# Scores and turned maxima round three PSUM banks, batch 0 rows copied inside SBUF, and an earlier turn back

**Trace summary.** How to read it: one execution, slowest core, us unless ns; L and a number is a source line. 1 busy time by engine, 2 the same in 40 slices (tenths; PEclk the granted TensorE clock), 3 DMA queues, 4 the chain that set the end, 5 groups by cost and what they waited for, 6 DMA issues and landing times.

```text
span 517.6 us, 7888 instructions
## 1 busy us (share of the span) xinstructions
PE 493.6 (95%) x2876; PEld 306.6 (59%) x2876; DVE 304.9 (59%) x549; ACT 263.9 (51%) x418; POOL 176.0 (34%) x196
## 2 busy tenths in 40 slices
PE   8989999999999999999969999999999999999992
PEld 7645523333323233334445367599999999999991
DVE  3755779999998989994554796233333333333321
ACT  2654277777777777776524303114444444444430
POOL 4500168772311111111000003004656665556642
PEclk9999999999999999999979999999999999999997
DMA  7796007776752555311022002122334443343432
GB/s 246 232 238 188 2 7 213 216 187 196 191 129 63 154 153 155 90 35 28 25 81 83 2 0 71 53 81 52 62 62 64 64 66 64 63 72 62 62 41 30
DMA packets 35860, 50.25 MB, mean 97 GB/s; under 512 B 6032, under 2 KB 28176, under 8 KB 35824
## 3 DMA queue, kind: packets, MB, share of 16 engines
q1 hardware_dynamic: 20512, 27.73, 19.8%
q0 software_dynamic: 7488, 10.23, 12.6%
q10 hardware_dynamic: 7824, 11.81, 7.1%
HBM read 33.69 MB, written 15.86 MB: 96 GB/s over the span
## 4 chain that ended last, share of the span: by engine, by line
PE 73%; DMA 13%; DVE 6%; issue 2%; ACT 2%; SPq 2%; POOLq 1%; POOL 0%; DVEq 0%
PE ps L1084 59%; PE ps L1170 11%; DMA out<-unit_region 10%; DVE neg_max L796 3%; DMA x_sb<-in_x 2%; PE ps L1414 1%; DMA unit_region<-qk_parts 1%; DVE rows L853 1%; SPq L343 1%; PE ps L1162 1%; ACT ctx_region L655 1%; PE ps L1299 1%; SPq L357 0%; DVE up_region L780 0%; POOLq L85 0%
## 5 line engine op out<-in xcount | busy, mean ns | idle before, releaser
L796 DVE TENSOR_REDUCE neg_max<-ps 128x2 f32<-128x1024 f32 x128 | 151.7, 1210 | 28.7 <-PE ps L1084 28.3
L655 ACT ACTIVATE ctx_region<-ps 128x512 f32<-128x512 f32 x256 | 139.7, 595 | 52.6 <-PE ps L1084 52.5
L1084 PE MATMUL ps<-unit_region 96*128 96x512 bf16 (+1 forms) x512 | 131.5, 382 | 4.0 <-DMA unit_region<-qk_parts 2.2
L1084 PEld LDWEIGHTS ps<-unit_region 96*128 96x128 bf16 (+1 forms) x512 | 47.0, 97 | 113.3 <-ACT ctx_region L655 73.2
L1084 PE MATMUL ps<-unit_region,ctx_region 128*128 128x128 f32 (+1 forms) x968 | 113.8, 274 | 0.0
L1084 PEld LDWEIGHTS ps<-unit_region,ctx_region 128*128 128x128 f32 (+1 forms) x968 | 110.5, 189 | 0.6 <-issue 0.3
L547 POOL DMA_INDIRECT out<-unit_region x39 | 61.7, 1582 | 55.8 <-DMA out<-unit_region 50.9
L520 POOL DMA_INDIRECT unit_region<-x_rows,unit_region x39 | 38.6, 989 | 117.7 <-DVE unit_region L1038 80.6
L1084 PE MATMUL ps<-dn_region,unit_region 128*128 (+1 forms) x330 | 78.2, 379 | 0.0
L713 ACT COPY ctx_region<-up_region 128x1536 f32 x39 | 57.3, 1472 | 34.7 <-PE ps L1084 33.7
L1059 DVE TENSOR_TENSOR unit_region<-unit_region,ps 128x384 f32<-128x384 f32 x39 | 21.6, 553 | 83.5 <-ACT unit_region L730 64.1
(11 more groups left out here) (151 smaller groups left out, 389.5 us busy)
## 6 DMA issues: line engine op xcount, KB each, us to landing
up_region<-in_w_upT ACTq DMA_DIRECT2D x9, 768.0 KB, 4.5
qk_parts<-up_region SPq DMA_DIRECT2D x32, 192.0 KB, 3.4
unit_region<-qk_parts SPq DMA_DIRECT2D x32, 192.0 KB, 4.2
unit_region<-qk_parts SPq DMA_DIRECT2D x32, 128.0 KB, 4.3
dn_region<-in_w_downT ACTq DMA_DIRECT2D x9, 384.0 KB, 5.2
ctx_region<-in_ctxT SPq DMA_DIRECT2D x4, 512.0 KB, 11.2
unit_region<-qk_parts SPq DMA_DIRECT2D x32, 64.0 KB, 4.4
x_rows<-rows SPq DMA_DIRECT2D x4, 512.0 KB, 3.8
```

What stands on the lines that cost most here:

```text
L655: nc.scalar.activation(probs[:, k % 8, :], bank(4 + k % 2), ACT.Exp).then_inc(exp_done, 1)
L796: nc.vector.tensor_reduce(neg_max[:, s, 2 * p:2 * p + 2], bank(2 * (p % 2), 2), AX.X, ALU.max, negate=True).then_inc(max_done, 1)
L1084: return nc.tensor.matmul(o_, w, m, start=start, stop=stop)
```

**Old kernel.**

| | before |
|---|---|
| time, median of 3 | 517.62 us |
| the profiled execution: its own time, its span | 520.69 us, 517.6 us |
| TensorE (PE) busy | 493.6 us (95%) |
| VectorE (DVE) busy | 304.9 us (59%) |
| ScalarE (ACT) busy | 263.9 us (51%) |
| one reduction of a pair of maxima on VectorE (mean) | 1210 ns |
| one exponential on ScalarE (mean) | 595 ns |
| 68 to 92 us: PE, DVE, ACT busy of 24.00 us | 24.00, 21.14, 18.02 |
| 92 to 116 us: PE, DVE, ACT busy of 24.00 us | 23.75, 21.85, 17.97 |
| 31.4 to 41 us: PE busy of 9.60 us, granted clock | 7.41, 0.82 |

**Task.**

```python
q = (layernorm(x) @ W_q), k, v = ctx @ W_kv                  # 16 heads of 16
attn = softmax(einsum('bhqd,bhkd->bhqk', q, k) * 16 ** -0.5)
x = x + tanh(g_xattn) * (einsum('bhqk,bhkd->bhqd', attn, v) @ W_proj + b_proj)
xf = layernorm(x)
w, e = top_k(xf @ gate_w.T, 2); w = softmax(w)               # 2 of 8 experts
y = sum over the chosen of w * (silu(xf @ wg[e].T) * (xf @ wu[e].T)) @ w_down[e].T
x = x + tanh(g_ffn) * (y + shared expert of the same form)
```

**Patch.** Three things. Scores and the turned maxima share the three banks 4, 5 and 7 in turn (the scores ahead of the first turn only 4 and 5), so a score mostly waits for the exponential of the score three uses back; ScalarE copies the turned maxima after the fifth exponential of a slot, not the sixth. The rows of batch 0 go by 48 DMAs of 64 KB from the parts in SBUF straight to the units in SBUF, not through DRAM. VectorE turns an even slot's finished output back behind the fourth pair of maxima, not the seventh.

```diff
@@ -56,9 +56,28 @@
 
 QK_ORDER = [(a, b) for b in range(B) for a in (1, 0)]
 QK_OUTS = H // 4
-PARTS_SENT = {1: (0, 1), 5: (2,), 9: (3,)}
+PARTS_SENT = {1: (1,), 5: (2,), 9: (3,)}
 UP_AT = (1, 2, 3, 5, 6, 7, 9, 10, 11)
 DOWN_AT = (13, 14, 15, 5, 6, 9, 10, 11, 1)
+SCORE_BANKS = (4, 5, 7)
+TURN_MAX = 3
+TURNED = -1
+
+
+def bank_uses():
+
+    order = [(u, k) for u in range(UNITS) for k in (*range(TURN_MAX + 1), TURNED, *range(TURN_MAX + 1, TB * HG))
+             if (u, k) != (UNITS - 1, TURNED)]
+    first = len(SCORE_BANKS) - 1
+    home, ahead, last = {}, {}, {}
+    for n, use in enumerate(order):
+        home[use] = SCORE_BANKS[n % first if n <= TURN_MAX else (n - TURN_MAX - 1 + first) % len(SCORE_BANKS)]
+        ahead[use] = last.get(home[use])
+        last[home[use]] = use
+    return home, ahead
+
+
+SCORE_HOME, SCORE_AHEAD = bank_uses()
 WHOLE_ORDER = [(1, 2), (1, 3), (0, 2), (0, 3)]
 SPLIT_ORDER = [(1, 2), (0, 2), (1, 3), (0, 3)]
 K_PARTS, Q_PARTS = sum(K_RUNS, ()), sum(Q_RUNS, ())
...
+COPIES = len(K_PARTS) + len(Q_PARTS)
 
 PLACE, TILE, WEIGHT = 0, 1, 2
 VALUES = 5
...
-    qk_parts = nc.dram_tensor("qk_parts", (2, B, NG, 3, HD * HG, T), BF16, kind="Internal").ap()
+    qk_parts = nc.dram_tensor("qk_parts", (2, B - 1, NG, 3, HD * HG, T), BF16, kind="Internal").ap()
     x_rows = nc.dram_tensor("x_rows", (N, D), F32, kind="Internal").ap()
 
     x_dram = x.rearrange("b (t p) d -> p (b t) d", p=P)
...
@@ -338,10 +358,16 @@
                 row = 0
                 for run in runs:
                     n = len(run)
-                    src = qk_parts[a, bass.ds(b, 1), g, 0:n, :, :].rearrange("a j (d h) n -> (a j d) (h n)", h=HG)
+                    src = qk_parts[a, bass.ds(b - 1, 1), g, 0:n, :, :].rearrange("a j (d h) n -> (a j d) (h n)", h=HG)
                     to = dst[row:row + n * HD, g, :, :].rearrange("p h n -> p (h n)")
                     sp.dma_start(to, src).then_inc(unit_in[g], 16)
                     row += n * HD
+
+            def copy_rows(g, a, dst, order):
+                half = P // 2 * (g % 2)
+                for i, j in enumerate(order):
+                    sp.dma_start(dst[i * HD:(i + 1) * HD, g, :, :], parts[half:half + P // 2, 0, a, j, g // 2, :]
+                                 ).then_inc(unit_in[g], 16)
 
...
             def send_max(u, g):
                 sp.wait_ge(nm_split, u + 1)
@@ -369,16 +395,15 @@
                     dst = q_unit[KROWS + j:KROWS + j + 1, g, :, :].rearrange("a h (t n) -> a (h t) n", n=P)
                     sp.dma_start(dst, nm_parts[:, j, :]).then_inc(nm_in[g], 16)
 
-            send_k(0)
-            send_q(0)
-            sp.wait_ge(k_out[0], 16 * QK_OUTS)
+            sp.wait_ge(low_done, QK_ORDER.index((1, 0)) + 1)
             for g in range(2):
-                load_rows(0, g, 1, k_unit, K_RUNS)
-            sp.wait_ge(q_out[0], 16 * QK_OUTS)
+                copy_rows(g, 1, k_unit, K_PARTS)
+            sp.wait_ge(low_done, QK_ORDER.index((0, 0)) + 1)
             for g in range(2):
-                load_rows(0, g, 0, q_unit, Q_RUNS)
+                copy_rows(g, 0, q_unit, Q_PARTS)
             for g in range(2, NG):
-                load_unit(0, g)
+                copy_rows(g, 1, k_unit, K_PARTS)
+                copy_rows(g, 0, q_unit, Q_PARTS)
             send_k(1)
             send_q(1)
             send_max(0, 0)
...
@@ -644,7 +669,7 @@
                 if not isinstance(u, int) or u >= 1:
                     act.wait_ge(nm_split, u)
                 act.wait_ge(nmT_ps, u + 1)
-                nc.scalar.copy(nmT[:, :], bank(7)[0:HG * TB, 0:P]).then_inc(nmT_sb, 1)
+                nc.scalar.copy(nmT[:, :], bank(SCORE_HOME[u - 1, TURNED])[0:HG * TB, 0:P]).then_inc(nmT_sb, 1)
 
             def exp_slot(u, g, first=False, more_max=True):
                 for k in range(TB * HG):
@@ -652,17 +677,19 @@
                     if k % HG == 0 and not (first and kt < 2):
                         act.wait_ge(pv_done, u * TB + kt - 1)
                     act.wait_ge(score_ps, u * TB * HG + k + 1)
-                    nc.scalar.activation(probs[:, k % 8, :], bank(4 + k % 2), ACT.Exp).then_inc(exp_done, 1)
-                    if k == 5 and more_max:
+                    nc.scalar.activation(probs[:, k % 8, :], bank(SCORE_HOME[u, k]), ACT.Exp).then_inc(exp_done, 1)
+                    if k == 4 and more_max:
                         copy_max(u + 1)
 
             exp_slot(0, 0, first=True)
 
+            for g in range(NG):
+                act.wait_ge(unit_in[g], 16 * COPIES)
...
@@ -864,7 +891,7 @@
                 put_beside(u - 1)
                 for p in range(2, 8):
                     max_pair(u + 2, p, u % 2)
-                    if p == 6 and u % 2 == 0:
+                    if p == 3 and u % 2 == 0:
                         turn_back(u - 1)
 
             for u in range(1, UNITS - 2):
@@ -1159,7 +1186,7 @@
 
             def turn_max(w, s):
                 pe.wait_ge(max_done, 8 * w + 8)
-                nc.tensor.transpose(bank(0 if isinstance(w, int) and w == 0 else 7)[:, 0:P], neg_max[:, s, :],
+                nc.tensor.transpose(bank(SCORE_HOME[w - 1, TURNED] if w else 0)[:, 0:P], neg_max[:, s, :],
                                     ident[:, :]).then_inc(nmT_ps, 1)
 
             def pv(u, s, kt, first=False):
@@ -1172,18 +1199,26 @@
                                             skip_group_check=True)
                 last.then_inc(pv_done, 1)
 
+            def bank_read(u, k):
+                ahead = SCORE_AHEAD[u, k]
+                if ahead is None:
+                    return
+                if ahead[1] == TURNED:
+                    pe.wait_ge(nmT_sb, ahead[0] + 2)
+                else:
+                    pe.wait_ge(exp_done, ahead[0] * TB * HG + ahead[1] + 1)
+
             def slot(u, bu, r, first=False, more_max=True, more_turn=True, also=lambda k: None):
 
                 s, w = r % NG, (r + 2) % NG
                 if more_max:
-                    pe.wait_ge(unit_in[w], 16 * LOADS * (bu + (r + 2) // NG + 1))
+                    pe.wait_ge(unit_in[w], 16 * (COPIES + LOADS * (bu + (r + 2) // NG)))
                 pe.wait_ge(nm_in[s], 16 * MROWS * (bu + r // NG + 1))
                 pe.wait_ge(v_done, u // NG + 1)
                 for k in range(TB * HG):
                     kt, h = k // HG, k % HG
-                    if not (first and k < 2):
-                        pe.wait_ge(exp_done, u * TB * HG + k - 1)
-                    mm(bank(4 + k % 2), k_unit[0:KROWS + MROWS, s, h, kt * P:(kt + 1) * P],
+                    bank_read(u, k)
+                    mm(bank(SCORE_HOME[u, k]), k_unit[0:KROWS + MROWS, s, h, kt * P:(kt + 1) * P],
                        q_unit[0:KROWS + MROWS, s, h, :]).then_inc(score_ps, 1)
                     if k == 1 and not first:
                         pv(u - 1, (r - 1) % NG, TB - 1)
@@ -1194,17 +1229,13 @@
                             max_tile(u + 2, kt * HG + i, w, lambda p: True)
                     if k == TURN_MAX and more_turn:
                         if first:
-                            pe.wait_ge(nmT_sb, 1)
                             pe.wait_ge(whole_sb, len(WHOLE_ORDER))
-                        else:
-                            pe.wait_ge(nmT_sb, u + 1)
+                        bank_read(u, TURNED)
                         turn_max(u + 1, (r + 1) % 2)
                     if more_max and h == HG - 1:
                         for i in range(2, HG):
                             max_tile(u + 2, kt * HG + i, w, lambda p: True)
                     also(k)
-
-            TURN_MAX = 3
 
             for b in range(2):
                 project_k(b, 0)
@@ -1217,7 +1248,7 @@
 
             def first_pair(w, p):
                 if p == 0:
-                    pe.wait_ge(unit_in[w], 16 * LOADS)
+                    pe.wait_ge(unit_in[w], 16 * COPIES)
                     if w == 0:
                         pe.wait_ge(rowsT_sb, 2)
                         pe.wait_ge(const_step, 3)
```

More of the change, by code:

```diff
@@ L275, in build @@
         split_step, split_done = sem("split_step"), sem("split_done")
-        k_out = [sem(f"k_out{b}") for b in range(B)]
-        q_out = [sem(f"q_out{b}") for b in range(B)]
+        k_out = [sem(f"k_out{b}") for b in range(1, B)]
+        q_out = [sem(f"q_out{b}") for b in range(1, B)]
         unit_in = [sem(f"unit_in{s}") for s in range(4)]
@@ L356, in send_parts @@
                     half = P // 2 * (g % 2)
-                    sp.dma_start(qk_parts[a, b, g, :, :, :].rearrange("j r n -> r j n"),
+                    sp.dma_start(qk_parts[a, b - 1, g, :, :, :].rearrange("j r n -> r j n"),
                                  parts[half:half + P // 2, b, a, :, g // 2, :]).then_inc(done, 16)
             def send_k(b):
-                send_parts(1, b, k_out[b])
+                send_parts(1, b, k_out[b - 1])
             def send_q(b):
-                send_parts(0, b, q_out[b])
+                send_parts(0, b, q_out[b - 1])
             def send_max(u, g):
```

(10 more changed lines are left out.)

**Forecast.** TensorE was taken to set the time, in the opening, in the attention slots and behind them. The terms 3 + 2 + 3.9 make 8.9 us less, so 508.7 us, between 505 and 512.5.

**Effect.** Change in run time: -1.6%.

The kernel after takes 509.19 us (median of 4 runs, 508.2 to 510.55), the kernel before 517.58 us (median of 4, 516.82 to 518.4). The ratio is 0.9836, with a 95% interval of 0.9813 to 0.986: 8.4 us less. The two profiled executions have spans of 517.6 and 507.3 us, which is 10.3 us apart. The profiled execution of the kernel before was a slow one: 520.69 us by the measure of the medians, where the profiled one after took 509.08 us.

The account below looks back on a forecast made before the run.

Parts of the forecast that it names:

- a third PSUM bank: Attention slots: removes the second score's wait for the exponential two scores back; 0.2 us a slot, 3 us in all.
- the earlier turn back: Even attention slots: the late turn back costs 0.5 us in six slots; moved into a gap, 0.35 us each, 2 us.
- the opening: Before the first pair of maxima: 2.19 us of waiting for rows through DRAM plus 1.7 us of slow clock, 3.9 us.
- a slow clock: Opening, behind the wait for rows: TensorE runs at a clock of 0.82 over that stretch, counted as 1.7 us.
- the 0.09 us per key tile: Attention slots: eight matmuls of about 0.21 us from the load at 107.56 would end some 0.09 us sooner.
- VectorE would give part of the gain back: Attention slots: VectorE's work already fills 21.85 of 24 us, so the third bank was counted at 0.2 us a slot.
- The slower outcome: Opening: small copies cost about 1 us each to issue, VectorE holds slots at old length; about 521 us; slower: chance 0.03.

**Why the prediction was right.**

508.7 us was predicted, and 509.19 us measured, inside the range. The sum had three terms: 3 us for a third PSUM bank, 2 us for the earlier turn back of a slot's output on VectorE, 3.9 us for the opening. The mechanism of the first two held, though each was built of parts of the wrong size. The third was too large in its second half, a slow clock.

**The main cause.** The gain of 8.4 us is the sum of three parts which hardly touch each other. Each was run alone, against the kernel before with one check of bounds on GpSimd added, which all these runs have and which took 516.9 us: the third bank for scores and turned maxima took 514.06 us (2.8 less), the turn back behind the fourth pair 514.17 us (2.7 less), the copies of batch 0 inside SBUF 514.87 us (2.0 less). That is 7.5 us together. Each median is good only to about a microsecond, since the runs of one kernel spread over 2 to 5 us, but marks inside the traces say the same: the opening ends 2.02 us sooner with the copies, the slots take 2.70 us less with the turn back, and 1.80 less with the third bank, which takes another 0.98 off the last two slots. In the kernel with all three changes these stretches are 2.03, 4.76 and 0.97 us shorter, 7.8 us in all. The last 0.6 us is within the spread of the runs (514.66 to 519.67 us in 20 of the kernel before).

**The banks: predicted 3 us, measured 2.8.** The prediction said that the second score of each key tile waits for the exponential two scores back, in a loop from TensorE to ScalarE and back that TensorE's busy time hides, and that a third bank opens it. That was right: in the trace after, the eight weight loads of a key tile stand in one run with no wait in it, where the last one had stood 0.37 us apart, and a key tile takes 2.83 us in place of 2.88. The step that was mis-sized is the 0.09 us per key tile; it is 0.05. The eight matmuls, 1.89 us before, take 1.84 us when nothing holds them, 0.23 each and not 0.21. (Eight times 0.21 is 1.68 us, so the 0.09 does not follow from that figure alone either.) The term was also cut down because VectorE would give part of the gain back. It does so only beside the late turn back: with the banks alone, the two key tiles around it still take 6.27 us in each of six even slots, about 0.05 us withheld each time, and the other key tiles gain in full. Once the turn back is early nothing is withheld, and VectorE still waits 0.45 to 0.48 us for TensorE once in an even slot and twice in an odd one. So the parts of the term were off in opposite directions: 1.8 us came from slots 0 to 13, and 1.0 us, a third of the term, from the last two (27.47 to 26.49 us), where there are no maxima to take; there TensorE had stood idle for exponentials, 0.47 us at a time. That the sum came to 2.8 us has luck in it.

**The turn back: predicted 2 us, measured 2.7.** The step was that the turn back stands ahead of an even slot's last reduction, for which the turn of the maxima waits, and that three pairs earlier it falls into a gap of half a microsecond. The trace shows just that: with the turn back moved and nothing else, VectorE's 0.53 us of idle is gone at that place, the fifth pair comes in time, and two slots take 23.20 us in place of 23.64. That is 0.44 us for each even slot, where 0.35 was counted; nothing of the stall was left.

**The opening: predicted 3.9 us, measured 2.0.** The step was 2.19 us of waiting for rows out of DRAM plus 1.7 us of slow clock behind it. The wait was there and is gone; the first pair of maxima starts at 33.39 us without waiting for its rows. With the copies alone that is worth 2.0 us, against a kernel that had waited 1.50 us and started the pair at 35.41. The slower outcome, in which each small copy costs about 1 us to issue, did not come: the 48 copies took 31.63 us to issue, 7.9 of them waiting for Q's parts, which leaves 0.49 us each. The term that failed is the slow clock, taken as a fixed cost from one trace. Between the two profiles of before and after it is there as counted (4.23 us saved, 1.65 of them by the clock), and this is most of why their spans differ by 10.3 us and the medians by 8.4. But three other kernels that read the rows through DRAM waited 1.50, 1.87 and 1.45 us there, and in none did the clock fall. An idle TensorE can bring such a fall: with the wait made 9.01 us long, the clock was 0.50 behind it, and the stretch of 2.61 us took 4.72; with 80 idle transposes in the same wait the clock stayed at 1.00 and the stretch took 2.61. That the short wait does the same now and then is likely but not shown. The one fall in four came behind the longest of the four waits, and it came only once TensorE had started again, so whether length or chance decides is open.

How often the kernel before pays is not known either, as only one of its executions has a trace. The mean granted clock of that one was 0.984. Of 27 other executions of the same kernel 4 had so low a mean and 14 had 0.987, which is also the mean of the kernel after in the trace with a slow projection and a full clock in the opening. That points to a fall in the opening which most executions do not pay.

The Trainium skill, page "TensorE: Matmul & The Clock Gate", Part 1, says that the slow state of the clock is the default and that activity lifts it. The two kernels with the long wait agree: only what TensorE did ahead of the stretch was different, and with it the clock, 0.50 or 1.2 GHz behind the idle wait and 1.00 or 2.4 GHz behind the filled one.

**What no term had.** The three terms come to 8.9 us and the three single runs to 7.5; the opening was 1.9 too high, the others 0.5 too low. That the total was met to half a microsecond owes something to such errors cancelling, and something to the spread of the runs.

**What to carry to other kernels.**

A busy share of 100% does not show that an engine is at its pace. Look at the weight loads: one that stands apart from its neighbours and waits for the reader of a PSUM bank can betray a loop between two engines. Here one more bank opened it, and the key tile gained 0.05 us of the 0.37 us by which the load stood apart: most of that idle time had delayed no matmul. A small operation on a nearly full engine is dear ahead of the result that the next engine waits for (the turn back of 0.70 us cost 0.44 us there) and can be free in a gap a few steps earlier: find the gap in its timeline, and move it there.

A stretch at a low clock in one trace is not a fixed cost. Take it with a chance, and look for the idle time ahead of it. If a wait can't be removed, try filling it with idle matmuls: behind a wait of 9 us that kept the clock at 1.00, and the kernel took 524.15 us in place of 526.64.

**What the runs showed that was not expected.**

The same instructions paid or did not pay for the clock at two places. Behind the wait of the opening (1.45 to 2.19 us idle) the clock fell in one of four traces. Behind the last slot TensorE waits 2.42 or 2.43 us for the attention's output in every trace, and the 16 matmuls of the projection that follow took 3.69 us with the bounds check alone and with the copies alone, 5.38 with the banks alone, 6.65 with the turn back alone, 6.53 in the kernel before and 6.19 in the kernel after:

```profile
253.23 6.19 PE L1111 MATMUL ps<-wp_sb,rows 128*128 128x256 f32 x16 [2.43 <-DVE rows L880]
```

From the last P times V to the turn of rows behind the projection that makes 8.62 to 11.15 us: 2.5 us of spread which no part of the change explains, and about as much as one of its three parts gives. So the marks ahead of and behind such a place, not the spans, tell what a small change did.
